# Spreading an output projection over the first scan groups of the next job, in a bidirectional Mamba layer on eight cores

## The diff under test

The body of `emit_C` becomes `emit_C_dt(j, dt)`, which does one of the eight tiles. Tiles 0 and 1 of job j-1 are emitted between the jobs, as before; tiles 2 and 3, 4 and 5, 6 and 7 are emitted inside channel tile 0 of job j, directly behind the accumulation of scan groups 0, 1 and 2. The last user of the bank `pw` is kept in `mk["pw_ev"]`, and each new user waits for it. In job 4 and later the FFN pump that stood in group 1 of channel tile 0 moves to group 0 of channel tile 1. The load of the backward output weights moves behind channel tile 0 of job 4. The last job's projection stays whole.

```diff
@@ h1_evac, pump_h1
+                        mk["pw_ev"] = h1s["relu"][q]
...
-                    pr = h1s["relu"].get(q - 1)
-                    wv = mk["wout_ev"].get(NKD - 1)
-                    tgt = max(pr or 0, wv or 0)
-                    if tgt:
-                        b.wait("tensor", sA, tgt)
+                    pv = mk.get("pw_ev")
+                    if pv:
+                        b.wait("tensor", sA, pv)
@@ emit_B_et, behind the yacc matmuls of group g
                     mk["yacc"][gg] = v
+                    if et == 0 and mk.get("cpend") is not None and g < 3:
+                        emit_C_dt(mk["cpend"], 2 * g + 2)
+                        emit_C_dt(mk["cpend"], 2 * g + 3)
+                        if g == 2:
+                            mk["cpend"] = None
                     if g == 0 and et + 1 < NET:
                         emit_prep_v(j, et + 1)
+                    if g == 0 and et == 1 and j >= 4:
+                        pump_h1(1)
                     if g == 1:
...
-                        if j >= 4:
+                        if j >= 4 and not (et == 0
+                                           and mk.get("cpend") is not None):
                             pump_h1(1)
@@ emit_C
-            def emit_C(j):
+            def emit_C_dt(j, dt):
...
+                if dt == 0:
+                    b.wait("tensor", sV, mk["gate"][(j, NET - 1)])
+                    if j > 0:
+                        b.wait("tensor", sBulkG, mk["wout_ld"])
+                pv = mk.get("pw_ev")
+                if pv:
+                    b.wait("tensor", sA, pv)
+                for et in range(NET):
+                    last = (et == NET - 1)
+                    v = b.op("tensor", lambda e, o=pw[:],
+                             w=wout_sb[:, et * D + dt * P:et * D + (dt + 1) * P],
+                             r=Y_sb[:, et * TC:(et + 1) * TC],
+                             st=(et == 0), sp=last:
+                             e.matmul(out=o, lhsT=w, rhs=r, start=st, stop=sp),
+                             sPE if last else None)
+                b.wait("scalar", sPE, v)
+                mk["wout_last"][j] = v
+                if dt >= 2:
+                    b.wait("scalar", sCat[dt % 2], mk["cat_dma"][dt - 2])
+                elif j > 0:
+                    b.wait("scalar", sCat[dt % 2], mk["cat_dma"][NKD - 2 + dt])
+                mk["wout_ev"][dt] = b.op("scalar", lambda e,
+                    o=cstage[:, (dt % 2) * TC:(dt % 2 + 1) * TC], pb=pw:
+                    e.activation(out=o, in_=pb[:], func=AF.Copy), sA)
+                mk["pw_ev"] = mk["wout_ev"][dt]
+                b.wait("gpsimd", sA, mk["wout_ev"][dt])
+                mk["cat_dma"][dt] = b.dma("gpsimd", sCat[dt % 2],
+                    cat_scr[row0 + dt * P:row0 + (dt + 1) * P, t0:t0 + TC],
+                    cstage[:, (dt % 2) * TC:(dt % 2 + 1) * TC])
+
+            def emit_C(j):
                 for dt in range(NKD):
...
+                    emit_C_dt(j, dt)
@@ the loop over jobs
                 if j >= 1:
-                    emit_C(j - 1)
+                    emit_C_dt(j - 1, 0)
+                    emit_C_dt(j - 1, 1)
+                    mk["cpend"] = j - 1
                 if j == 4:
...
-                    mk["wout_ld"] = emit_wout_load("b", mk["wout_last"][3])
                 for et in range(NET):
                     emit_B_et(j, et)
+                    if j == 4 and et == 0:
+                        mk["wout_ld"] = emit_wout_load("b", mk["wout_last"][3])
```

More of the change, by code:

```diff
@@ L843, in emit_C @@
                 row0 = 0 if fwd else D
[L844 to L849, removed]
-                for dt in range(NKD):
[L851 to L875, removed]
```

## The computation

```
xn  = layernorm(x)                                   # x: [8, 2048, 1024], one sequence a core
s   = concat([mamba(xn, *_f), flip(mamba(flip(xn), *_b))]) @ wproj.T + bproj
g   = silu(relu(xn @ Wq1.T + b1) @ Wq2.T + b2)       # Wq1, Wq2: ternary weights
out = x + s * g

def mamba(x, ...):                                   # d_inner 2048, 16 states
    u, z = split(x @ win.T)
    u = silu(causal_conv4(u) + bconv)
    dt, B, C = split(u @ wx.T);  delta = softplus(dt @ wdt.T + bdt)
    h_t = exp(delta_t * A) * h_{t-1} + delta_t * u_t * B_t ;  y_t = sum_n h_t * C_t
    return ((y + u * Dp) * silu(z)) @ wout.T
```

## Where the time went without the edit

| what | before |
|---|---|
| median of 3 runs | 6496.21 us (6488.91 to 6511.26) |
| profiled execution, its own time | 6494.79 us |
| its span, slowest core | 6493.2 us (cores: 6464.5 to 6493.2) |
| VectorE busy | 4695.9 us, 72% |
| TensorE busy (matmul) | 2772.4 us, 43% |
| ScalarE busy | 2121.6 us, 33% |
| mean granted TensorE clock, slowest core | 0.677 |

### One profiled run, no edit

The page is one execution under the profiler, slowest core; times in us unless marked ns, Lnnn a source line. Parts: engine busy times, 40 slices in busy tenths (PEclk is TensorE's granted clock), DMA queues, the critical chain, the costliest instruction groups (busy, mean ns, idle before and its releaser), DMA issues. The chain is left out here.

```text
span 6493.2 us, 36162 instructions; the slowest of 8 cores (6464.5 to 6493.2 us)
## 1 busy us (share of the span) xinstructions
PE 2772.4 (43%) x8066; PEld 926.5 (14%) x8066; DVE 4695.9 (72%) x5351; ACT 2121.6 (33%) x3486; POOL 449.0 (7%) x782
## 2 busy tenths in 40 slices
PE   2053333433343333333354445444544444334588
PEld 1010010111111011110011111111111111111233
DVE  3327888588858886788858885888588876887012
ACT  3014333333333333333333333333333343333000
POOL 0110000000000000000010000000000000000111
PEclk9965555656565556655576667666766666566799
DMA  6631111111111111111131111111111111000533
GB/s 190 155 50 43 23 24 26 46 23 23 23 48 23 24 23 47 26 23 25 24 77 36 34 33 51 33 35 35 53 33 33 35 37 40 23 22 24 145 93 107
DMA packets 149844, 303.29 MB, mean 47 GB/s; under 512 B 53360, under 2 KB 70400, under 8 KB 146560
## 3 DMA queue, kind: packets, MB, share of 16 engines
q0 software_dynamic: 85936, 241.80, 16.0%
q1 hardware_dynamic: 63696, 59.18, 3.0%
HBM read 331.35 MB, written 50.59 MB: 59 GB/s over the span
## 5 line engine op out<-in xcount | busy, mean ns | idle before, releaser
L733 ACT ACTIVATE dA_sl<-delta_sb,A_sb 128x512 bf16<-128x512 bf16 x2048 | 1309.2, 710 | 2508.6 <-DVE h_sl L785 2091.4
L800 PE MATMUL py<-h_sl,ident 128*128 128x512 bf16 x2048 | 908.5, 594 | 2611.2 <-DVE h_sl L785 2054.0
L759 DVE TENSOR_TENSOR_SCAN h_sl<-dA_sl,hcar,dBu_sb 128x512 bf16<-128x512 bf16 x1024 | 1231.5, 1264 | 27.6 <-DVE dBu_sb L748 1.4
L766 DVE TENSOR_TENSOR_SCAN h_sl<-dA_sl,hcar,dBu_sb 128x512 bf16<-128x512 bf16 x1024 | 1231.5, 1264 | 27.3 <-DVE dBu_sb L748 0.9
L748 DVE TENSOR_TENSOR dBu_sb<-du_sb,B_bc 128x2048 bf16<-128x2048 bf16 x512 | 625.1, 1221 | 330.8 <-ACT dA_sl L733 289.8
L800 PEld LDWEIGHTS py<-h_sl,ident 128*128 128x128 bf16 x2048 | 231.1, 127 | 3233.5 <-issue 3218.3
L536 PE MATMUL pdb<-xn_cm,wslot 128*128 128x512 bf16 x1024 | 440.3, 609 | 567.6 <-DMA wslot<-win_sl_f 273.9
L785 DVE TENSOR_TENSOR h_sl<-h_sl,C_bc 128x2048 bf16<-128x2048 bf16 x512 | 627.4, 1225 | 55.9 <-DVE hcar L776 4.5
L447 PE MATMUL pw<-xn_cm,w1f 128*128 128x512 bf16 x1024 | 405.2, 566 | 0.0
L536 PE MATMUL px<-xn_cm,wslot 128*128 128x512 bf16 x1024 | 331.5, 482 | 46.9 <-DMA wslot<-win_sl_f 46.9
L829 DVE SCALAR_TENSOR_TENSOR ytmp<-u_sil,cvec,py 128x512 bf16<-128x512 bf16 x128 | 95.7, 748 | 271.2 <-PE py L800 271.2
(11 more groups left out here) (117 smaller groups left out, 2592.2 us busy)
## 6 DMA issues: line engine op xcount, KB each, us to landing
wslot<-win_sl_f POOLq DMA_DIRECT2D x128, 256.0 KB, 3.9
wslot<-win_sl_b POOLq DMA_DIRECT2D x128, 256.0 KB, 3.8
xst<-x SPq DMA_DIRECT2D x32, 512.0 KB, 3.9
wstg<-w1t_sl POOLq DMA_DIRECT2D x8, 2048.0 KB, 9.6
wstg<-w2t_sl POOLq DMA_DIRECT2D x32, 512.0 KB, 4.2
B_bc<-bc_scr POOLq DMA_DIRECT2D x8, 2048.0 KB, 8.7
C_bc<-bc_scr POOLq DMA_DIRECT2D x8, 2048.0 KB, 13.0
qst<-w1t_sl POOLq DMA_DIRECT2D x64, 256.0 KB, 3.7
```

Of the source, the lines that this page charges most:

```text
L733: e.activation(out=o, in_=i, func=AF.Exp, scale=sc),
L759: e.tensor_tensor_scan(out=o, data0=d0, data1=d1, initial=i, op0=ALU.mult, op1=ALU.add),
L766: e.tensor_tensor_scan(out=o[:, ::-1], data0=d0[:, ::-1], data1=d1[:, ::-1], initial=i, op0=ALU.mult, op1=ALU.add),
L800: e.matmul(out=o, lhsT=ident[:], rhs=r, start=st, stop=sp), sPE if last else None)
```

## Measured

The kernel now needs 2.1% more time.

The changed kernel takes 6631.77 us (median of 8 runs, 6626.19 to 6657.55) against 6503.29 us for the kernel before on the same chip: a ratio of 1.0207, 95% interval [1.0192, 1.0222]. It is slower, as forecast, but by 128 us and not by 86; the time lies above the stated range.

The account below looks back on a forecast made before the run. VectorE was taken to limit the scan stage. Per boundary, 46.3 us lost in the loops against 34 saved left 12.3 lost, 86 us for seven: 6582 us expected, between 6535 and 6620.

Parts of the forecast that it names:

- The main cause: First three scan groups of each next job: a serial loop with three gaps of 15.1 us, 46.3 us lost per boundary.
- what the shorter boundary saves: Between jobs: two projection tiles ahead of the scans, not eight, cut VectorE's mean wait of 41.4 us by 34.
- the gap that is left between `du` and the first scan input: Start of each boundary: VectorE's remaining wait for its first scan input, forecast at 7.5 us.
- later costs put at nothing: After the first three scan groups: later h1 pumps stay off the path; no term for the moved weight load.
- The other side: Gaps overlapped at full clock, about 9 us each: 27 against 34 saved, about 6447 us; chance of over 0.3% faster 0.06.

## Review

### Why the prediction was right about the direction and too small in size

**The main cause: right, and sized right.** The change postpones six of the eight output-projection tiles into the first three scan groups of the next job, but on ScalarE the evictions of each pair stand ahead of the decay factors of the next group, and on TensorE the pair stands behind the accumulation of the group just scanned. VectorE, which limits this stage, then waits for a chain in which nothing overlaps. The forecast was 46.3 us lost per boundary; the traces show 45.9, or 321 us over seven. This order is the cause by experiment: with the factors put ahead of the evictions, and nothing else changed, the kernel took 6450 us, 182 less than the changed kernel and 0.8% less than the kernel before. The loss in the loop fell from 45.9 to 14.0 us a boundary, and 4.2 came up behind it; what stayed is VectorE's wait for the sign passes behind the second pair, by that run's trace. And with all six tiles behind one group, so that the chain closes once and not three times, it took 6533 us, 98 less. The chain as the changed kernel's trace has it, ScalarE and TensorE behind group 0 of the first boundary:

```profile
1189.68 1.87 PE L799 MATMUL py<-h_sl,ident 128*128 128x512 bf16 x4 [14.45 <-DVE h_sl L784]
...
1191.35 5.66 PE L864 MATMUL pw<-Y_sb,wout_sb 128*128 128x512 bf16 x15
...
1197.43 0.60 ACT L874 ACTIVATE cstage<-pw 128x512 bf16<-128x512 f32 x1 [19.07 <-PE pw L864]
...
1198.17 3.61 PE L864 MATMUL pw<-Y_sb,wout_sb 128*128 128x512 bf16 x16 [1.17 <-ACT cstage L874]
...
1201.94 0.60 ACT L874 ACTIVATE cstage<-pw 128x512 bf16<-128x512 f32 x1 [3.91 <-PE pw L864]
1202.43 2.54 ACT L732 ACTIVATE dA_sl<-delta_sb,A_sb 128x512 bf16<-128x512 bf16 x4
```

Each row begins about where the one above it ends; ScalarE had been free for 19 us with the factors' inputs ready. The Trainium skill says in "PSUM — Partial Sum Buffer", section "Engine vs sequencer instructions", that the queues of ScalarE and VectorE are strict FIFO; the trace agrees, by these 19.07 us in which ready factors stayed behind an eviction.

**The step that failed: what the shorter boundary saves.** With two tiles ahead of the scans in place of eight, the forecast took 34 us off VectorE's wait at each boundary. It read 35 from the boundary of jobs 0 and 1 (first scan input 3.3 us behind the second eviction and not behind the eighth), and scaled that to the mean wait of 41.4 us. Measured are 28.9. The mean wait hid two kinds of boundary, and the trace of the kernel before showed both:

- At jobs 1, 2 and 4 the six later tiles took 35.5, 35.3 and 31.9 us, because ScalarE's third eviction waited 9.8, 9.0 and 7.3 us for an earlier store, and the tile behind that wait took 5.1 to 6.4 us in place of 3.6.
- At jobs 3, 5, 6 and 7 they took 27.0 us, six times 4.5. The wait was about as long only because the first tile itself ended late: its eviction starts 5.4 to 7.4 us after `du`, VectorE's last product ahead of the scan inputs, against 0.1 to 0.5 us at the other three. The change leaves that part in place. At jobs 5, 6 and 7 the PSUM bank is held by an FFN tile whose eviction comes only after the softplus passes; at job 3 the load of the backward constants holds TensorE until after `du`.

The six tiles therefore took 30.1 us in the mean, not 34. The timeline of the kernel before shows one boundary of each kind, job 1 and job 5:

```profile
1189.31 0.60 ACT L871 ACTIVATE cstage<-pw 128x512 bf16<-128x512 f32 x1 [9.81 <-DMA cat_scr<-cstage]
```

```profile
3966.81 0.43 DVE L716 TENSOR_TENSOR du_sb<-delta_sb,u_sil 128x512 bf16<-128x512 bf16 x1 [2.82 <-ACT delta_sb L703]
3966.91 0.69 ACT L410 ACTIVATE h1st<-pw,b1c 128x512 bf16<-128x512 f32 x1 [0.20 <-ACT delta_sb L703]
3967.95 6.14 PE L861 MATMUL pw<-Y_sb,wout_sb 128*128 128x512 bf16 x16 [4.67 <-ACT h1st L410]
3974.25 0.60 ACT L871 ACTIVATE cstage<-pw 128x512 bf16<-128x512 f32 x1 [6.65 <-PE pw L861]
```

The last 1.2 us come mainly from a wait that is new. At jobs 1, 2 and 4 the factors were ready after the change, but the load of B was not; it ended the waits there, 3.0, 3.6 and 0.9 us after the factors would have. Before, it had had 44 us at job 1. At jobs 1 and 2 this is so on the profiled slowest core; the other seven took 7.9 to 8.5 us there, which is what the forecast expected.

So the gap that is left between `du` and the first scan input was put at 7.5 to 8 us and is 12.9 on average, which cost 5 us times seven, 36 us. That the held bank is the cause at jobs 5, 6 and 7 is shown by experiment: with that one FFN eviction moved ahead, the three gaps fell from 15.1, 15.1 and 14.0 to 8.1, 8.1 and 8.0 us, and the first tile from 6.2 us to 3.6 at job 5. The timeline ahead of job 5 in the changed kernel, first ScalarE (FFN eviction, two projection evictions), then VectorE:

```profile
4042.92 0.69 ACT L410 ACTIVATE h1st<-pw,b1c 128x512 bf16<-128x512 f32 x1 [0.20 <-ACT delta_sb L702]
4050.09 0.60 ACT L874 ACTIVATE cstage<-pw 128x512 bf16<-128x512 f32 x1 [6.49 <-PE pw L864]
4054.60 0.60 ACT L874 ACTIVATE cstage<-pw 128x512 bf16<-128x512 f32 x1 [3.91 <-PE pw L864]
```

```profile
4057.88 1.23 DVE L747 TENSOR_TENSOR dBu_sb<-du_sb,B_bc 128x2048 bf16<-128x2048 bf16 x1 [14.64 <-ACT dA_sl L732]
```

**A second step that failed: later costs put at nothing.** The forecast said that the later FFN tiles stay off the path, and it had no term for the moved weight load. Channel tile 1 loses 18.8 us in all, 14.7 of it at job 4, where the output-weight load is now issued right ahead of the input weights of job 5 on the same queue. The input projection waits for these weights, the moved FFN tile stands behind the projection on TensorE, and ScalarE has that tile's eviction ahead of the next factors. It is the same fault of order as in the main cause:

```profile
3426.55 3.57 PE L535 MATMUL px<-xn_cm,wslot 128*128 128x512 bf16 x8 [11.97 <-DMA wslot<-win_sl_b]
...
3440.87 0.69 ACT L410 ACTIVATE h1st<-pw,b1c 128x512 bf16<-128x512 f32 x1 [8.73 <-PE pw L446]
```

```profile
3444.17 1.23 DVE L747 TENSOR_TENSOR dBu_sb<-du_sb,B_bc 128x2048 bf16<-128x2048 bf16 x1 [11.10 <-ACT dA_sl L732]
```

Moved alone on the kernel before, this load costs 6.7 us in the trace and nothing that the time shows (ratio 0.9996 [0.9976, 1.0016]). Of the other 8.0 us the traces put 2.9 down to the load's later start behind the postponed tiles and some 4.8 to the moved FFN tile, whose eviction held ScalarE for 8.73 us. Channel tile 1 of jobs 5 and 6, with the moved tile and without the load, loses 1.0 and 3.2 us. No run moved the FFN tile alone, so this division is read from traces and not shown by experiment.

**The sum again, with measured terms:** 321 lost in the loops, 202 saved in the first gaps, 19 lost at channel tile 1, 3 ahead of `du`: 140 of the 144.5 us between the spans. The forecast had 324, 238, 0 and 0.

**The other side.** The strongest way to a faster kernel was said to be an overlap of the tiles with accumulation and factors. It did not happen in the changed kernel, but the run with the factors ahead brought such an overlap about, and it ended on that side, at 6450 us. That this is close to the 6447 us named for it is chance: there three gaps were to cost 27 us against 34 saved, while here they cost 18 against 30, and job 4 lost 27.5 us once.

### What to carry to other kernels

Work moved "beside" other work overlaps it only if no engine's order puts it between two steps of the same chain. Before interleaving, write down for each engine what stands directly behind the moved instructions, and emit what the limiting engine needs next ahead of anything that waits for its last result, small side tasks such as a quantization pass included. When a long wait is shortened, split it first, at every boundary of its kind, into the part that goes and the part that stays (here a late first tile behind a held PSUM bank), and look for the second-latest arrival (here a broadcast load of B): waits of equal length can be made of different parts, and their average says nothing about what is left.

### What the runs showed of the hardware

The same 16 matmuls of a tile take 3.61 us when they follow another tile, 4.2 to 5.7 us behind an accumulation that ends an idle stretch of TensorE (changed kernel), and 5.0 to 6.4 us directly behind an idle stretch (both kernels). The mean granted clock of two stretches of the first boundary (stretch, us, busy of each engine, then the clock, DMA share and GB/s), the eight tiles in a row in the kernel before:

```profile
1174.00:1218.00 44.00, 27.91 (x114) 11.01 (x112) 0.77 (x2) 8.01 (x15) 4.67 (x9) 0.92 0.34 120
```

and the six postponed tiles among the scans in the changed kernel:

```profile
1182.00:1252.00 70.00, 30.35 (x106) 11.55 (x108) 23.86 (x25) 14.03 (x24) 4.87 (x9) 0.72 0.14 44
```

The mean granted clock of the stretch that holds the projection fell from 0.92 to 0.72 of 2.4 GHz once it was cut up; in the scans behind it, it is 0.51 in both kernels, so nearly all at the lower level, 1.2 GHz. The busy time of all projection matmuls rose from 245.7 us to 269.3. The Trainium skill, "TensorE: Matmul & The Clock Gate", section "HAM oscillation — how this bites in real kernels", warns that an idle gap between bursts of matmuls takes TensorE back to its lower clock; the trace agrees. The price falls on the first tile of each pair: 5.1 us in the mean of 21, against 3.61, some 31 us in all on VectorE's path.
